# Routing by a list of token indices, with gathering tiles, in place of a scatter into zeroed slots

**Profiler page.** One profiled execution on the slowest core, in us unless ns is written; L12 is line 12 of the kernel. 1 busy time (PEld: TensorE's weight loads), 2 busy tenths in 40 slices (PEclk: granted clock), 3 DMA queues, 4 the chain that ended last, 5 costly groups with the idle time before them and its releaser, 6 DMA issues. The chain is left out here.

```text
span 3703.1 us, 62003 instructions
## 1 busy us (share of the span) xinstructions
PE 3152.0 (85%) x22206; PEld 2606.9 (70%) x22206; DVE 1554.8 (42%) x3515; ACT 1537.1 (42%) x4385; POOL 1248.5 (34%) x1366
## 2 busy tenths in 40 slices
PE   2888836997978828979999999759699999996998
PEld 1777735886756625657888888648578888875998
DVE  2777740002556620024444444300344444444776
ACT  1555512433346612215555555324255555552222
POOL 0000021001200030016777776410177777673111
PEclk9999967999989958989999999779899999996999
DMA  6565506884200024310000000168200000000000
GB/s 183 124 142 132 124 25 244 309 298 163 66 13 1 1 84 145 114 38 14 15 15 15 15 15 6 48 223 297 85 12 13 16 12 12 11 1 18 26 27 29
DMA packets 155601, 289.87 MB, mean 78 GB/s; under 512 B 53244, under 2 KB 127128, under 8 KB 137496
## 3 DMA queue, kind: packets, MB, share of 16 engines
q1 hardware_dynamic: 147672, 268.16, 23.4%
q0 software_dynamic: 7680, 18.36, 1.7%
HBM read 241.11 MB, written 45.35 MB: 77 GB/s over the span
## 5 line engine op out<-in xcount | busy, mean ns | idle before, releaser
L720 POOL TENSOR_SCALAR L_probs<-L_probs,L_inverse 112x375 f32<-112x375 f32 x512 | 648.7, 1267 | 118.1 <-issue 118.1
L866 DVE TENSOR_REDUCE L_negmax<-bank 112x1 f32<-112x375 f32 x768 | 394.5, 541 | 451.0 <-PE bank L479 376.4
L678 ACT ACTIVATE L_probs<-bank,L_negmax 112x375 f32<-112x375 f32 x768 | 434.5, 571 | 202.5 <-DVE L_negmax L866 197.6
L506 PE MATMUL bank<-ident,L_probs 112*125 112x112 f32 x2304 | 399.3, 282 | 19.9 <-POOL L_probs L720 13.4
L506 PEld LDWEIGHTS bank<-ident,L_probs 112*125 112x125 f32 x2304 | 337.9, 189 | 92.3 <-issue 52.8
L718 POOL TENSOR_TENSOR L_inverse<-L_sums,neg_one 112x1 f32<-112x1 f32 x512 | 297.0, 580 | 147.2 <-ACT L_probs L678 146.7
L658 ACT ACTIVATE L_probsT<-bank 125x336 f32<-125x336 f32 x512 | 231.5, 452 | 250.8 <-PE bank L506 250.7
L640 ACT ACTIVATE v<-bank 125x512 f32<-125x512 f32 x192 | 114.8, 598 | 267.7 <-PE bank L432 267.7
L706 POOL TENSOR_TENSOR L_stats<-L_stats,neg_half 112x1 f32<-112x1 f32 x48 | 26.9, 561 | 538.8 <-DVE L_stats L783 538.8
L521 PE MATMUL bank<-L_probsT,v 125*64 125x112 f32 x3072 | 207.2, 270 | 1.1 <-ACT L_probsT L658 1.1
L738 POOL DMA_INDIRECT L_got<-slots_out,slot_out x48 | 57.4, 1196 | 442.5 <-POOLq L1414 236.3
(11 more groups left out here) (287 smaller groups left out, 7128.3 us busy)
## 6 DMA issues: line engine op xcount, KB each, us to landing
L0t_w<-in_F_w SPq DMA_DIRECT2D x70, 1024.0 KB, 5.3
L2t_w<-in_F_w SPq DMA_DIRECT2D x42, 1024.0 KB, 5.3
L_keys<-spread_k SPq DMA_DIRECT2D x64, 376.0 KB, 6.5
L_ctxT<-in_ctxT SPq DMA_DIRECT2D x48, 375.0 KB, 3.4
L1t_w<-in_F_w SPq DMA_DIRECT2D x16, 1024.0 KB, 5.9
slots_in<-zeros SPq DMA_DIRECT2D x4, 1792.0 KB, 16.3
L_q<-spread_q SPq DMA_DIRECT2D x128, 56.0 KB, 2.2
spread_k<-L_k_hi SPq DMA_DIRECT2D x16, 376.0 KB, 2.5
```

The costliest lines, as they stand in the source:

```text
L506: ins = pe.transpose(psT[h % len(psT)][0:SJ, j * T:(j + 1) * T], probs[h % NB][:, j * SJ:(j + 1) * SJ], core.ident[0:T, 0:T])
L678: act.activation(probs[e % NB][:, :], psS[e % 2][0:T, 0:S], ACT.Exp, bias=negmax[b.par][:, e:e + 1], accum_out=sums[b.par][:, e:e + 1]).th ...
L720: pool.tensor_scalar(probs[h % NB][:, :], probs[h % NB][:, :], inverse[b.par][:, h:h + 1], None, ALU.mult)\
L866: dve.tensor_reduce(negmax[b.par][:, h:h + 1], psS[h % 2][0:T, 0:S], AX, ALU.max, negate=True).then_inc(maxed.sem, 1)
```

**Old kernel.**

| what | value |
|---|---|
| time, median of 3 runs | 3704.24 us (3701.56 to 3704.76) |
| the profiled execution, its own time | 3704.95 us |
| its span in the trace | 3703.1 us |
| granted TensorE clock, mean | 0.931 |
| TensorE matmuls, busy | 3152.0 us, 85% |
| VectorE / ScalarE / GpSimd, busy | 1554.8 / 1537.1 / 1248.5 us |
| DMA | 289.87 MB, mean 78 GB/s |

**Computes.**

```python
# layer 0: two of eight experts, softmax over the two
gate_logits = xs @ Wg
weights, sel = jax.lax.top_k(gate_logits, TOP_K)
weights = jax.nn.softmax(weights.astype(jnp.float32), axis=1)
h = jax.nn.relu(jnp.einsum('td,edf->etf', xs, W1) + b1[:, None, :])
out_e = jnp.einsum('etf,efd->etd', h, W2) + b2[:, None, :]
picked = out_e[sel, tok[:, None]]
out = jnp.einsum('tk,tkd->td', weights, picked)
# layer 1: two of eight, at most `capacity` tokens each, in order of token; the rest dropped
pos = jnp.cumsum(mask.astype(jnp.int32), axis=0) * mask - 1
keep = (pos < capacity) & mask
exp_in = jnp.zeros((E, capacity, d)).at[e_flat, p_eff].set(flat[t_flat], mode='drop')
# layer 2: one of eight experts (argmax of the softmax)
# layer 3: two of sixteen, every expert computed for every token ("dense")
```

**Change tried.** The buffer of slots, its zeros and the scatter are gone. The normed rows are stored to DRAM as they are (`tokens`, four stores, one for each group of four batches). The routing makes from each token's slot a one-hot row over the lanes of a tile and a row over the tiles that holds the token's number; 16 matmuls for each choice sum their products to a table `rows_of`, the token number for each slot (0 where none is). Each tile gathers its rows by it: one indirect DMA for 128 rows in L0 and L2, four of 112 rows in L1, issued by GpSimd. In all four routings the statistics and the norm go in four groups, interleaved, and the wait for the constants stands later on VectorE and on TensorE.

```diff
@@ load_start
-            pool.memset(core.held["zeros"][:, :, :], 0.0).then_inc(core.filled_sem, 1)
-            sp.wait_ge(core.filled_sem, 1)
-            for r in range(core.slots_in.shape[0] // (B * T)):
-                sp.dma_start(core.slots_in[r * B * T:(r + 1) * B * T, :].rearrange("(t b) d -> t b d", b=B),
-                             core.held["zeros"][:, :, :]).then_inc(core.zeroed_sem, 16)
@@ route
+    CH = -(-tile // P) if tile else 0
+    CW = tile // CH if tile else 0
+    NI = NT * CH
...
+            listed = [sb(f"listed{k}", [T, B, NI]) for k in range(topk)]
+            hot = [sb(f"hot{k}", [T, B, CW]) for k in range(topk)]
...
+                      (spare, core.consts["spare"][:, 0:topk, :]), (ids, core.consts["ids"]),
+                      (at_list, core.consts[f"at_list{CW}"][0:NI + 1].partition_broadcast(T)),
+                      (lanes, core.consts["lanes"][0:CW].partition_broadcast(T))]
...
-        GROUPS, GB = 2, B // 2
+        GROUPS, GB = 4, B // 4
@@ route, sync
+                if tile:
+                    for g in range(GROUPS):
+
+                        sp.wait_ge(normed_ready.sem, normed_ready.at((g + 1) * GB))
+                        sp.dma_start(core.tokens[g * GB * T:(g + 1) * GB * T, :].rearrange("(b t) d -> t b d", t=T),
+                                     h_all[:, g * GB:(g + 1) * GB, :]).then_inc(tokens_stored.sem, 16)
+                    sp.wait_ge(tokens_stored.sem, tokens_stored.at(16 * GROUPS))
@@ route, gpsimd
-                    for k in range(topk):
-                        pool.wait_ge(slots_ready.sem, slots_ready.at(k + 1))
-                        for b in range(B):
-                            pool.indirect_dma_start(
-                                out=slots[:, :],
-                                out_offset=bass.IndirectOffsetOnAxis(ap=core.slot_in[:, k, b:b + 1], axis=0),
-                                in_=h_all[:, b, :], in_offset=None).then_inc(scattered.sem, 16)
-                    pool.wait_ge(scattered.sem, scattered.at(16 * B * topk))
@@ route, tensor
-                pe.wait_ge(weights.sem, weights.at(16 * len(loads)))
...
                 turn(0)
                 turn(1)
+
+                pe.wait_ge(weights.sem, weights.at(16 * len(loads)))
...
+                    for k in range(topk):
+                        for b in range(B):
+                            if b % (B // 2) == 0:
+
+                                pe.wait_ge(hot_ready.sem, hot_ready.at(2 * k + b // (B // 2) + 1))
+                            ins = pe.matmul(psI[0:CW, 0:NI], hot[k][:, b, :], listed[k][:, b, :],
+                                            start=(k + b == 0), stop=(k == topk - 1 and b == B - 1))
+                    ins.then_inc(list_made.sem, 1)
@@ route, vector
-                v.wait_ge(weights.sem, weights.at(16 * len(loads)))
...
+                statistics(0)
+                statistics(1)
+                normalise(0)
+                statistics(2)
+                normalise(1)
+                statistics(3)
+                normalise(2)
+                normalise(3)
+
+                v.wait_ge(weights.sem, weights.at(16 * len(loads)))
                 v.wait_ge(made_G.sem, made_G.at(B))
...
+                        v.tensor_tensor(listed[k][:, :, :], of_list(to[:, :]),
+                                        at_list[:, 0:NI].unsqueeze(1).broadcast_to([T, B, NI]), ALU.is_ge)
+                        v.drain()
+                        v.tensor_reduce(row[:, :], listed[k][:, :, :], AX, ALU.add)
+                        v.drain()
+                        v.tensor_scalar(row[:, :], row[:, :], -1.0, float(CW), ALU.add, ALU.mult)
+                        v.drain()
+                        v.tensor_tensor(lane[:, :], to[:, :], row[:, :], ALU.subtract)
+                        v.tensor_tensor(listed[k][:, :, :], of_list(row[:, :]),
+                                        at_list[:, 0:NI].unsqueeze(1).broadcast_to([T, B, NI]), ALU.is_equal)
+                        v.drain()
+                        v.tensor_tensor(listed[k][:, :, :], listed[k][:, :, :], of_list(ids[:, :]), ALU.mult)
+                        for half in range(2):
+                            hs = slice(half * B // 2, (half + 1) * B // 2)
+                            v.tensor_tensor(hot[k][:, hs, :], lane[:, hs].unsqueeze(2).broadcast_to([T, B // 2, CW]),
+                                            lanes[:, :].unsqueeze(1).broadcast_to([T, B // 2, CW]), ALU.is_equal)\
+                                .then_inc(hot_ready.sem, 1)
+                        v.drain()
+
+                    v.wait_ge(list_made.sem, list_made.at(1))
+                    v.tensor_copy(core.rows_of[0:CW, 0:NI], psI[0:CW, 0:NI])
@@ expert_tiles
-                    sp.dma_start(xs[t.par][:, :, :], rows(slots_in, t)).then_inc(x_here[t.par].sem, 16)
...
+            @block.gpsimd
+            def _(pool):
+                for t in range(NT):
+                    if t >= 2:
+
+                        pool.wait_ge(xT_made.sem, xT_made.at(t - 1))
+                    for c in range(CH):
+                        pool.indirect_dma_start(
+                            out=xs[t % 2][:, c, :], out_offset=None, in_=core.tokens[:, :],
+                            in_offset=bass.IndirectOffsetOnAxis(ap=core.rows_of[0:CW, t * CH + c:t * CH + c + 1], axis=0))\
+                            .then_inc(rows_here[t % 2].sem, 16)
```

More of the change, by code:

```diff
@@ L394, in _ @@
                         next_load(Batch(0, n + 2))
-                sp.wait_ge(core.zeroed_sem, 16 * (core.slots_in.shape[0] // (B * T)))
             @block.tensor
@@ L1059, in route @@
     M = -(-B * T // tile) if tile else 0
-    slots = core.slots_in
+    CH = -(-tile // P) if tile else 0
+    CW = tile // CH if tile else 0
+    NI = NT * CH
     ctx = ExitStack()
@@ L1078, in route @@
         at_expert = sb("at_expert", [T, E])
-        m1, m2, i1, i2, total, kept, place = (sb(n, [T, B]) for n in ("m1", "m2", "i1", "i2", "total", "kept", "place"))
+        m1, m2, i1, i2, total, kept = (sb(n, [T, B]) for n in ("m1", "m2", "i1", "i2", "total", "kept"))
         if affine:
@@ L1094, in route @@
             spare = sb("spare", [T, topk, B])
+            place = [sb(f"place{k}", [T, B]) for k in range(topk)]
+            ids, at_list, lanes = sb("ids", [T, B]), sb("at_list", [T, NI + 1]), sb("lanes", [T, CW])
+            row, lane = (sb(n, [T, B]) for n in ("row", "lane"))
+            listed = [sb(f"listed{k}", [T, B, NI]) for k in range(topk)]
+            hot = [sb(f"hot{k}", [T, B, CW]) for k in range(topk)]
         weights = core.counter("weights")
@@ L1102, in route @@
         to_count, counted = core.counter("setup_done"), core.counter("cums")
-        slots_ready = core.counter("o_ready")
-        scattered = core.counter("scattered")
+        hot_ready, list_made = core.counter("o_ready"), core.counter("made_O")
+        tokens_stored = core.counter("tokens_stored")
         loads = [(wg, w["wg"])]
@@ L1112, in route @@
             loads += [(upto, core.consts["upto"]), (keepgoing, core.consts["keepgoing"].partition_broadcast(T)),
-                      (spare, core.consts["spare"][:, 0:topk, :])]
+                      (spare, core.consts["spare"][:, 0:topk, :]), (ids, core.consts["ids"]),
+                      (at_list, core.consts[f"at_list{CW}"][0:NI + 1].partition_broadcast(T)),
+                      (lanes, core.consts["lanes"][0:CW].partition_broadcast(T))]
             if how == "cap":
@@ L1119, in route @@
         psL, psG = core.bank[0:4], core.bank[4]
-        pos, tot = core.bank[5], core.bank[6]
-        GROUPS, GB = 2, B // 2
+        pos, tot, psI = core.bank[5], core.bank[6], core.bank[7]
+        GROUPS, GB = 4, B // 4
         with nc.Block() as block:
@@ L1138, in _ @@
                         .then_inc(rstd_ready.sem, 1)
-                if tile:
-                    for k in range(topk):
-                        pool.wait_ge(slots_ready.sem, slots_ready.at(k + 1))
-                        for b in range(B):
-                            pool.indirect_dma_start(
-                                out=slots[:, :],
-                                out_offset=bass.IndirectOffsetOnAxis(ap=core.slot_in[:, k, b:b + 1], axis=0),
-                                in_=h_all[:, b, :], in_offset=None).then_inc(scattered.sem, 16)
-                    pool.wait_ge(scattered.sem, scattered.at(16 * B * topk))
             def turned(b):
@@ L1217, in _, with statistics @@
                 v = dve
-                v.wait_ge(weights.sem, weights.at(16 * len(loads)))
-                for g in range(GROUPS):
+                def statistics(g):
                     of = range(g * GB, (g + 1) * GB)
@@ L1229, in _, with normalise @@
                         .then_inc(var_ready.sem, 1)
-                for g in range(GROUPS):
+                def normalise(g):
                     v.wait_ge(rstd_ready.sem, rstd_ready.at(g + 1))
@@ L1341, in _ @@
                         v.drain()
```

(55 more changed lines are left out.)

**Outcome.** Faster: a run takes 3.0% less time than it did.

The changed kernel took 3589.08 us (median of 4, 3583.07 to 3597.65), the kernel before in the same runs 3702.90 us. The ratio is 0.9695, 95% interval 0.9674 to 0.9717: 114 us less, within the forecast range and 0.1 us from its likeliest value.

What follows compares the result with a forecast made beforehand. The prediction took TensorE as otherwise the busiest engine, standing still in the three places the change touches. Gains of 20 + 30 + 65 = 115 us bring 3704 to 3589 us, between 3568 and 3618.

Steps and rivals of the forecast that it cites:

- these stretches of the three routings: End of the routings of L0 to L2: scatter of 113 us replaced by 48 us of list work, gain 65 us.
- The start: First attention: without 7 MB of zeros its loads are in near 21 us, not 40.70; gain 20 us.
- Ahead of the scores: Start of four routings: statistics run under the wait for constants, scoring starts near 493, not 500.51; gain 7.5 us each.
- The price of the list: End of three routings: list work in place of the scatter costs 19, 19 and 10 us, so 48.
- VectorE's part: List work in the routings: comparisons, one-hot rows and drains take VectorE 6 us for each choice.
- the last eight: End of the list work: the second choice's last eight small matmuls on TensorE, priced at 0.2 us each.
- the second choice's places: List work where there are two choices: these places, hidden before, add 3 us.
- The whole from the places to the first gather: L0's routing: list work, last matmuls, copy and stage change together take 19 us.
- a gather and its landing hide under the first expert's weights: Start of the tiles: a gather of about 1.2 us and its landing hide there, later under a tile of 8.1 us.
- The feared way to the other side: All 64 tiles: gathers compete with weights, TensorE waits about 3 us each, adding 190 us, ending at 3780; slower 0.03.
- the three terms: Gains forecast at the start, ahead of the scores and at the routings' ends: 20 + 30 + 65 = 115 us.

**Why the prediction was right, and where its steps missed.**

**The main cause of the measured outcome.** The kernel took 114 us less, and most of it is the scatter that is gone. The scatter was a chain of 80 indirect DMA issues on GpSimd, 0.94 us each and 0.30 us apart, at the end of three routings (L0, L1 and L2, the first three of the four layers) while TensorE stood still. The kernel before, with 32 of them left out (the second choice's in L0 and L1) and nothing else changed, took 3654.8 us in place of 3702.4, 47.5 us less, 42.4 of it in the two stretches between the logits (the finished scores) and the first load of expert weights. In place of the chain came 21 us (in L0) of work on VectorE and TensorE, the stage change included, and the first tile needs one gather or four in place of a whole scatter. From the trace before to the trace after, these stretches of the three routings are 63.7 us shorter together; the prediction had 65. With the list and gathers alone, the zeros still written and the statistics and waits as before, the kernel took 3648.6 us in place of 3702.3, 53.7 us less with an interval of 43 to 67. The Trainium skill, page "Perfetto Trace Analysis", section "DMA Instruction — SWDGE (GPSIMD)", says that such a bar ends when the descriptors are made and not when the data has moved; the trace agrees, with 0.94 us for a scatter's bar and 2.6 us from issue to landing. It is the bars that are in a chain: all 80 scatters landed 2.5 to 2.9 us after their issue, so the data did not pile up behind them.

**The start: without the zeros' writes the first attention's loads need not queue, forecast 20 us.** Right: VectorE's release came at 20.87 us in place of 40.70. With the zeros put back alone it was at 40.4 us again and the kernel took 15.9 us more.

**Ahead of the scores: the statistics run while the constants load, forecast 7.5 us in each of four routings.** Near in sum, 28.3 us for 30: the logits came 7.6, 5.7, 8.7 and 6.3 us earlier, and the new order of statistics and waits alone gave the kernel before 31.9 us. L1 falls short: its first scores start 9.7 us after the stage's first load, and with the new order alone they started 6.5 us after it. The three constants more put off the last one's issue by 1.4 us, and it then took 4.2 us to be there in place of 2.5; why it lands more slowly is open.

**The price of the list.** Two errors, opposite in sign. VectorE's part, comparisons and one-hot rows, was right (6 us forecast for each of a token's two choices, 5.9 measured). A matmul was priced at 0.2 us by a row that counts records: an fp32 matmul leaves two records, and costs 0.44 us at the 0.50 clock of a routing. So the 16 of a choice take 7.04 us, more than the 2.35 us in which VectorE makes their one-hot rows, and TensorE works on for 6.0 us after VectorE is done, where 1.6 us had been forecast for the last eight. Against it, the second choice's places took 1.9 us, not 3, and the time taken off was larger: the prediction measured the old stretch to the load of rows at 575.9, but the weights, which decide the start of L0's tiles, were issued at 577.3 before and 0.2 us after the gather now. The whole from the places to the first gather took 21.0 us in L0, with 19 forecast.

**The step that failed: "a gather and its landing hide under the first expert's weights".** The prediction put it at nothing. In L0 and L2 the weights still come last, but the experts' first matmul stands 11.6 and 10.8 us after their issue in place of 10.1 and 9.7. In L1, with four gathers for a tile, the rows come last, and it stands at 16.3 us in place of 10.7: 8.3 us in all three. Holding the weights back until the rows were there brought L1's transposes from 13.5 to 7.7 us after the first gather (and the kernel to 3597.6 us, since the weights then came last), and in L0 and L2 the experts' first matmul then stood 10.2 and 9.9 us after the weights' issue. The rows are slow through the weights that are in flight. The Trainium skill, page "DMA: Bandwidth & Descriptors", section "Anatomy of one DMA — SWDGE (gpsimd) path", gives about 2.0 us plus the bytes divided by 436,000 for one such DMA; an estimate by it for 112 rows of 1 KB is 2.3 us. The shortest landing in the changed kernel's trace, 2.6 us, is close to it; the longest, 10.0 us, is not. Its section "SWDGE vs HWDGE vs iDMA" says that DMAs from GpSimd and those of SyncE feed different queues within each DMA engine, which takes from them in turn. The delay is in keeping with that, but no run here shows the turns.

**The feared way to the other side**, that gathers compete with the weights and TensorE waits 3 us for rows in each of 64 tiles, did not come. Waits of TensorE over the tiles of L0, before and then after:

```profile
PE bank L1482 <- DMA L0t_xs<-slots_in: 55.4, 1, 55.4
PE bank L1494 <- DMA L0t_b<-in_F_b: 32.9, 18, 8.7
```

```profile
PE bank L1545 <- DMA L0t_b<-in_F_b: 20.2, 13, 3.4
PE bank L1533 <- DMA L0t_xs<-tokens,rows_of: 9.0, 1, 9.0
```

The one wait for rows is the first tile's; in L1 and L2 too there is one each, 14.7 and 6.7 us. The competition is there, but the gathers have more room than the prediction gave them. It hid them under one tile of 8.1 us; in fact each gather behind the first two of L0 is issued when the tile two before it has been transposed, 13.8 to 18.3 us ahead of its use. It lands after 6.5 us in the middle, and in the tiles behind the first all rows were there at least 7.5 us before their transposes (7.2 in L2, 13 in L1). And L0's waits for weights fell from 32.9 to 20.2 us.

**What the prediction did not have.** Stages that the change hardly touches moved by up to 14 us: L0's tiles after the first matmul took 276.5 to 283.6 us in five traces of kernels that gather and 288.3 to 290.4 in three of kernels that load rows in order; the attention of L0 took 449.1 to 453.0 us with the list and 444.9 to 445.5 without. That the total was hit within 0.1 us is partly luck: by the two traces the three terms give 28.3 + 63.7 + 19.8 = 111.8 us, 4.5 us are given back elsewhere, and the changed kernel's profiled execution is 8.6 us above the median of its four. The cause of the longer attention is open. It is not the earlier start, as it stayed at 453.0 us with the zeros put back; TensorE waits there for the loads of spread queries 28.8 to 32.2 us in sum where it was 26.4 to 28.7. Why the tiles of L0 run faster is open too: that rows and weights no longer share one queue is only argued.

**What to carry to other kernels.**

A scatter by indirect DMAs costs the engine that issues them a time for each, here 0.94 us and 0.30 between them for 112 rows of 1 KB. Where the next stage needs all of them, invert the index and let each consumer gather, so that only the first gather stands on the path. Price fp32 matmuls by the span of a group and the clock of that stage, not by the count of records. A small load that the path needs lands later when megabytes of weights start with it: look at its landing under that load before saying that it hides. Holding the weights back was no remedy here, it cost 9 us. And count from the code's waits how far ahead a load is issued: two tiles ahead, landings of 6.5 us cost nothing here.

**What the runs showed of the hardware that had not been expected.**

- Landing of a gather: for 128 rows of 1 KB 5.2 to 8.0 us while expert weights stream at some 290 to 300 GB/s (L0 and L2); for 112 rows 6.3 to 10.0 us at the start of L1's tiles (252 GB/s) and 2.6 to 5.2 us after it (95 GB/s). The issue on GpSimd takes 0.92 to 0.95 us under either load, and 1.0 to 1.2 us for the first of a stage.
- Loads issued by SyncE behind 7.3 MB of writes take longer to issue too: 1.8 to 2.8 us each for the first eight in the kernel before, 0.34 to 0.43 in the changed one.
- An fp32 matmul of 112 x 128 weights and 35 columns, 0.44 us at a granted clock of 0.50.
- An attention stage whose instructions are the same takes 445 us in three traces of kernels that scatter and 449 to 453 us in five of kernels with the list, with and without the zeros' traffic at the start.
